# Reading the fold before the Newton chain in four of sixteen attention groups

## What was changed

In the groups from 2 on whose first gap follows quad 1 (4, 7, 10 and 13), VectorE's order becomes: moments, fold read, Newton chain, blocks placed, normalised rows. In the other groups the order stays as it was. `first_gap` and `gap_follows` move out to where VectorE's program can call them. No operation is added or dropped.

```diff
-        def normalise(grp):
+        def normal_moments(grp):
             h = h1s[:, grp % 2, :, 0:D]
             for kk in range(2):
                 last = dve.bn_stats(stats[:, kk, :], h[:, kk, :])
...
             link(dve.tensor_scalar(var[:], moments[:, :, 1], EPS, None, ALU.add))
+
+        def normal_scales(grp):
             link(dve.tensor_scalar(seed[:], var[:].bitcast(I32), 1, None, ALU.logical_shift_right))
...
             if grp >= 2:
-                normalise(grp - 2)
+                normal_moments(grp - 2)
+            if grp >= 2 and first_gap(grp) > 1:
+                normal_scales(grp - 2)
             if grp >= 1:
                 fold_out(grp - 1)
-            if grp >= 2:
+            if grp >= 2 and first_gap(grp) > 1:
                 normal_rows(grp - 2)
+            if grp >= 2 and first_gap(grp) == 1:
+                normal_scales(grp - 2)
             if grp == 1:
                 dve.wait_ge(blk_zeroed, 1)
             if grp >= 1:
                 place_blocks(grp - 1)
+            if grp >= 2 and first_gap(grp) == 1:
+                normal_rows(grp - 2)
             if grp >= 2:
                 places_out(grp - 2)
...
             if grp == LAST:
                 rank_read_out(grp - 1)
                 places_out(grp - 1)
-                normalise(grp - 1)
+                normal_moments(grp - 1)
+                normal_scales(grp - 1)
```

More of the change, by code:

```diff
@@ L254, in tile_of, with gap_follows, first_gap @@
         return KT * (grp // HG) + 2 * (grp % HG) + kk
+    def gap_follows(quad):
+        return quad % 3 == 2
+    def first_gap(grp):
+        return next(at for at in (1, 2, 3) if gap_follows(GQUADS * grp + at))
     def sync(sp):
@@ L601, in after @@
                 own_scores(preparing(grp, 2), UB)
[L603 to L608, removed]
         if initial:
```

## What the kernel has to compute

```python
h = tok(x, 2, coeff_weight, base_embed_weight, lang_bias)     # softmax(coeff[x]) @ bases
h = h + attn(layernorm(h), Wv, bv, Wo, bo)
h = h + ffn(layernorm(h), router, w13, w2)

# attn: p = x @ Wv.T + bv, 16 heads of 16; q = k = v = p
scores = einsum('bhqd,bhkd->bhqk', q, k) / sqrt(16)
out = einsum('bhqk,bhkd->bhqd', softmax(scores), v)           # then @ Wo.T + bo
# ffn: top 2 of 8 router logits, softmax of the two, silu(gate) * up, w2, weighted sum
```

## Baseline

| | |
|---|---|
| time, median of 3 | 858.98 us (856.56 to 859.11) |
| the profiled execution's span | 888.7 us, at a mean granted TensorE clock of 0.950 |
| TensorE / ScalarE / VectorE busy in the span | 87% / 62% / 56% |
| exponentials (L835) | 342, 466.1 us busy; idle ahead of them 36.2 us for score products |
| group 7, 284 to 296 us | TensorE busy 9.95, VectorE 10.66, ScalarE 9.61 of 12 us; clock 1.00 |
| group 7: making the rows (L946 to L955) | 292.29 to 294.21 us |
| group 7: placing the blocks (L900) | 1.17 us, from 294.12 us |
| group 4, 187 to 201 us | granted clock 0.71; four ScalarE waits for TensorE, 3.5 us |

### Its profile

How to read it: one execution, slowest core, us unless ns; L and a number is a source line. 1 busy time by engine, 2 the same in 40 slices (tenths; PEclk the granted TensorE clock), 3 DMA queues, 4 the chain that set the end, 5 groups by cost and what they waited for, 6 DMA issues and landing times.

```text
span 888.7 us, 16615 instructions
## 1 busy us (share of the span) xinstructions
PE 774.5 (87%) x5229; PEld 304.1 (34%) x5280; DVE 498.1 (56%) x1540; ACT 548.1 (62%) x519; POOL 363.3 (41%) x340
## 2 busy tenths in 40 slices
PE   4678989978998899989999899379999999999992
PEld 2222222222222222222222122235555555555551
DVE  6615556545665647657546458765555455555540
ACT  1258999959997899989999899312222222222220
POOL 7651200302524311441233035225666666766652
PEclk9769999969999999999999899679999999999997
DMA  1030101012011011201110121849999999999973
GB/s 39 2 92 1 37 1 48 2 48 72 13 36 49 13 37 48 72 13 37 49 49 2 48 60 31 104 112 164 170 158 158 158 162 164 159 165 153 162 123 37
DMA packets 141353, 67.72 MB, mean 76 GB/s; under 512 B 114817, under 2 KB 136979, under 8 KB 141284
## 3 DMA queue, kind: packets, MB, share of 16 engines
q1 hardware_dynamic: 125252, 49.32, 27.1%
q0 software_dynamic: 16032, 17.55, 13.8%
HBM read 22.52 MB, written 17.56 MB: 45 GB/s over the span
## 4 chain that ended last, share of the span: by engine, by line
PE 62%; issue 12%; ACT 10%; DVE 10%; DMA 2%; another core or an unknown queue 2%; SPq 1%; POOL 0%; ACTq 0%; DVEq 0%; POOLq 0%
PE PS L1578 18%; PE PS L368 18%; PE PS L1587 10%; ACT shared L835 10%; PE PS L356 9%; PE PS L412 2%; PE PS L389 1%; DMA room<-room 1%; PE PS L413 1%; PE PS L461 1%; DVE room L874 1%; PE PS L396 1%; DMA out<-room,idx_tok 0%; DVE room L926 0%
## 5 line engine op out<-in xcount | busy, mean ns | idle before, releaser
L835 ACT ACTIVATE shared<-PS 128x1536 f32<-128x1536 f32 x342 | 466.1, 1501 | 56.6 <-PE PS L356 36.2
L368 PE MATMUL PS<-shared,va 128*32 128x512 f32 x2048 | 281.9, 623 | 2.7 <-DVE room L1346 2.3
L1578 PE MATMUL PS<-w_p,room 128*128 x783 | 184.1, 382 | 3.7 <-DMA room<-room 1.9
L674 POOL DMA_INDIRECT slots<-pair_no,room x60 | 59.3, 989 | 277.4 <-DVE room L1022 263.3
L356 PE MATMUL PS<-room,ak 32*128 32x512 bf16 x1024 | 136.0, 393 | 39.1 <-ACT shared L835 34.3
L1544 POOL DMA_INDIRECT out<-room,idx_tok x68 | 111.1, 1634 | 67.0 <-ACT room L1633 33.4
L1628 ACT ACTIVATE shared<-PS 128x512 f32<-128x512 f32 x68 | 40.6, 597 | 156.8 <-PE PS L1578 121.0
L1659 DVE SCALAR_TENSOR_TENSOR shared<-shared,room,PS 128x512 f32<-128x512 f32 x68 | 50.9, 748 | 126.4 <-ACT shared L1628 120.7
L356 PEld LDWEIGHTS PS<-room,ak 32*128 32x128 bf16 x1024 | 33.0, 91 | 236.5 <-ACT shared L835 191.7
L1578 PEld LDWEIGHTS PS<-w_p,room 128*128 128x128 f16 x816 | 80.3, 98 | 86.4 <-issue 4.9
L1587 PE MATMUL PS<-shared,room 128*128 x816 | 101.3, 273 | 8.1 <-issue 6.2
(11 more groups left out here) (306 smaller groups left out, 622.0 us busy)
## 6 DMA issues: line engine op xcount, KB each, us to landing
room<-w SPq DMA_DIRECT2D x24, 512.0 KB, 4.4
xrows<-room SPq DMA_DIRECT2D x16, 258.0 KB, 3.3
out<-room SPq DMA_DIRECT2D x16, 256.0 KB, 3.5
room<-room SPq DMA_TRANSPOSE x135
room<-xrows,idx_tok POOLq DMA_INDIRECT x68
out<-room,idx_tok POOLq DMA_INDIRECT x68
slots<-pair_no,room POOLq DMA_INDIRECT x60
xT<-xT SPq DMA_DIRECT2D x3, 256.0 KB, 5.9
```

Of the source, the lines that this page charges most:

```text
L368: last = pe.matmul(PS[32 * slot:32 * slot + 32, ACC, :], g.va[:, KT * (grp // HG) + kt, c, :], prob[:, (4 * quad + slot) % (RING * WIDE), ...
L674: pool.indirect_dma_start(g.slots, bass.IndirectOffsetOnAxis(pos_i[:, grp % 2, 2 * k + kk:2 * k + kk + 1].bitcast(U32), 0), g.pair_no[:, t ...
L835: act.activation(prob[:, at:at + n, :].rearrange("p n q -> p (n q)"), PS[:, buf:buf + n, :].rearrange("p c q -> p (c q)"), ACT.Exp).then_i ...
L1578: last = pe.matmul(PS[:, up_bank(k) + half, :], xsT[:, k, 2 * a + c, :], g.w13_p[:, w, c, ds(e, 1), FF * half:FF * half + FF].rearrange("p ...
```

## On the chip

Run time went down by 0.72%.

The kernel with the change takes 848.05 us (median of 10 runs) against 856.19 us for the kernel before (median of 10); the ratio is 0.9928, 95% interval 0.9905 to 0.9952. By the ratio that is 4 to 8 us, about 6.2 us, faster; the medians themselves differ by 8.1 us.

What follows compares the result with a forecast made beforehand. ScalarE's exponentials set the attention's pace, TensorE feeding them with little to spare. Groups 7, 10 and 13 give 2.3, 1.7 and 0.9 us, together 4.9; less some 0.8 leaves 4 to 5: 854.5 us, range 851.5 to 858.0.

Steps and rivals of the forecast that it cites:

- the wait at the turn reaches ScalarE: Attention stretch: TensorE feeds ScalarE at 1.32 against 1.39 us, so a TensorE stall reaches ScalarE nearly whole.
- ScalarE's idle times: Gain counted at the turn: group 7 2.3 us, group 10 1.7 us, group 13 0.9 us, together 4.9.
- group 4 gives nothing: Group 4: no gain in this trace, since its fold came late and VectorE waited 2.75 us for it.
- The 1 us set against a full clock: Group 4 at the full clock: the change might give about 1 us.
- about 0.8 us goes to new waits at the blocks: Block placing: some 0.8 us taken off the gain for new waits, a rest of 0.3 us at most in group 7.
- the 4.7 estimated: Group 7: Newton chain (2.7 us) and four block copies (1.17 us) follow, blocks ready at fold end plus 4.7 us.
- The loss that the forecast feared: Shifted idle brings TensorE's lower clock into two more groups, 3.5 us each, ending near 862 us; slower 0.06.

Runs made afterwards that it cites:

- a second trace before: The kernel before, unchanged, traced a second time: one execution, 853.12 us.
- the comparison made beside the filled waits: The kernel with the change, unchanged, timed again against the kernel before (median 855.29 us) beside the filled waits: 846.60 us, ratio 0.9917.

## Looking back

### Why the prediction was right in its mechanism and too small in its sum

The main cause: in three of sixteen groups (7, 10 and 13) TensorE stood at the turn, the transpose of what VectorE makes of the fold, because VectorE was still in the Newton chain of other rows when the fold was ready. TensorE's order is fixed, so the score products behind the turn came late and ScalarE, which sets the pace of the attention (busy 28.7 to 28.8 of 28.9 to 29.3 us in these groups with the change), idled. With the chain behind VectorE's reading of the fold, the waits of 2.0, 1.7 and 0.8 us are gone, and the kernel falls from 856.19 to 848.05 us (ratio 0.9928, about 6.2 us).

- That the wait at the turn reaches ScalarE, and that reading the fold first removes it: right. With the wait kept and filled with idle work the three groups were 1.98, 1.42 and 0.74 us longer than with the change. The forecast took ScalarE's idle times, 2.3, 1.7 and 0.9 us, 4.9 together. With the change ScalarE still waits 0.18 and 0.28 us in groups 7 and 10, and 4.1 us were gained in the three groups, 4.5 with group 8 behind the first.
- That group 4 gives nothing where its fold comes late: right. It takes 31.51 us in a second trace before and 31.72 after. The 1 us set against a full clock did not come: in each trace ScalarE stood for 4.5 to 6.2 us between group 3 and group 4, and group 4 began at the lowered clock. Its fold ended 7.2 us into the group in the second trace before, where that of group 7 ended 4.9 us into it. What the change gives there at the full clock no run shows.
- That about 0.8 us goes to new waits at the blocks, which TensorE's next step reads: wrong. In group 7 VectorE placed them 4.6 us behind the fold's end (263.09 to 267.73), close to the 4.7 estimated, and TensorE came for them at that moment; its matmul did not wait. Yet it is close: with the making of the normalised rows (1.9 us in the trace before, where the forecast said 1.8) put ahead of the blocks again, TensorE waited 1.9 us for them in all four changed groups and the kernel took 861.06 us, no better than the kernel before with 858.47 beside it (ratio 1.0027). So moving the rows, which alone shows no gain clear of noise (ratio 0.9978, 0.9951 to 1.0005), is what keeps the gain of reading the fold first.
- That the granted clock stands only on the side of the loss: this is the step that failed. The forecast counted the first wait of ScalarE in each group and named the lowered clock (1.2 GHz in place of 2.4) only as a risk of the change. The kernel before was already paying it: in three traces with these waits (two of the kernel before, one with only the rows moved) the clock fell to 0.50 behind the wait twice of three in group 7 and once of three in group 10, and group 7 took 32.83 us with it and 31.42 without. With VectorE's order as before and the waits filled with products of zeros, the clock did not fall in these groups of the one trace and the kernel was already 2.9 us faster (ratio 0.9966, interval 0.9942 to 0.9991). The loss that the forecast feared did not come: with the change neither trace shows a clock of 0.50 from group 5 to group 15.

The first trace of the kernel before had shown the fall. In group 10 the turn waited until 381.88; behind it ScalarE waited a second time, and the clock stood at 0.50 (a row of the timeline, then a stretch with the busy time of PE, PEld, DVE, ACT and POOL, granted clock, DMA share and GB/s):

```profile
384.68 1.45 ACT L835 ACTIVATE shared<-PS 128x1536 f32<-128x1536 f32 x1 [0.57 <-PE PS L356]
```

```profile
384.00:386.00 2.00, 2.00 (x15) 0.30 (x11) 1.77 (x10) 1.43 (x2) 0.00 (x0) 0.50 0.00 0
```

The Trainium skill, on the page "TensorE: Matmul & The Clock Gate", section "What's actually happening", says that the array's clock is set to one of two levels by how busy the engine has recently been. The traces agree: the granted clock was 1.00 or 0.50, and it fell behind three of the six unfilled waits at the turn in groups 7 and 10 and, in the one trace with them filled with products of zeros, behind none.

The sum that the runs give is 4.2 us for the waits and 2.9 us for what filling them with work saves, 7.1 us, in the comparison made beside the filled waits; the first comparison gave 6.2. The forecast had 4 to 5 us, and its price of the waits came out right, in part by luck: the 0.8 us that it took off for the blocks was not lost there, and the waits themselves were worth some 0.4 to 0.8 us less than the 4.9 it started from. The 2.9 us is what it left out. The rest of the miss is the start, which has nothing to do with the mechanism: the forecast went from 858.98 us, the median of three runs, and ten runs of the same kernel have a median of 856.19, 2.8 us less.

Not all of the 2.9 us (0.8 to 5.0) is shown to be the clock. Each of the three traces with these waits unfilled shows one stretch at 0.50 behind a turn in the three groups, worth 1.4 us in group 7 and up to 2 us in group 10. The timed runs fit that: by their mean granted clock (0.9711 before, 0.9732 with the waits filled) an execution with filled waits spends an estimated 3.7 us less at 0.50. In both traces of the kernel before, a late wait of ScalarE in group 13 (1.15 and 1.29 us, the clock at 1.00 ahead of it) adds to the difference, and what causes it is open.

One wait of the same kind is left. In group 2, whose order was not changed, the turn waits 1.50 us behind the Newton chain in every trace, with the change too, and ScalarE idles 1.74 us there. What reading the fold first would give in that group was not run.

### What to carry to other kernels

When an engine that works in a fixed order serves two chains, put the short step that another engine stands waiting for ahead of the long chain that nobody needs yet, and then look at the next point where the two engines meet: here the gain came only because the blocks were also pulled ahead of the row making. Price a TensorE wait with what the granted clock does behind it, not by the wait alone; filling the wait with harmless work helps to tell the two apart.

### What the runs showed of the hardware

A wait of TensorE of about 2 us can cost two thirds more through the clock: the same 2.0 us wait in group 7 made the group 2.2 us longer in one trace (31.42 against 29.26) and 3.6 us in another (32.83), where the granted clock was 0.50 for some 3 us behind it. It does not always follow: of the ten waits of 1.7 to 2.05 us at the turn or at the blocks in four traces it followed six times; it followed none of the three waits of 0.8 us in group 13, nor any of the seven of 1.50 us in group 2, one in each trace. Undisturbed groups repeat to a few hundredths of a microsecond (groups 7, 10 and 13 with the change: 29.26, 29.27 and 28.87 us, then 29.26, 29.25 and 28.87), so that their lengths in a single trace resolve effects that lie within the scatter of timed runs (844.96 to 855.46 us for the same kernel).
